# Softmax reciprocals regrouped through DRAM and by VectorE, with the heads normalised one product later

### What does this kernel compute?

```
h = relu(layernorm(x))                       # x: 8 x 1024 x 512
q, k, v = heads of h @ Wq.T, h @ Wk.T, h @ Wv.T   # 16 heads of 32
a = einsum('bhnd,bhmd->bhnm', q, k) * D ** -0.5 + (adj + adj)[:, None]
row_nonzero = any(a != 0, axis=-1)
p = softmax(where(row_nonzero, a, -inf)); p = where(isnan(p), 0, p)
o = einsum('bhnm,bhmd->bhnd', p, v)
y = x + o.transpose(0, 2, 1, 3).reshape(B, N, D) @ Wo.T
```

### What does the change do?

The reciprocals are no longer repeated before they are transposed. VectorE writes them once, 128 x 8 values, in an order with the head outside (`rec_one`). SyncE stores them to DRAM (4 KB) one slot after the product and loads them back one slot later in four transfers, one for each head, so that each band of 32 partitions holds the 8 values of its head for 32 rows (`rec_moved`). Each transfer moves 128 pieces of 8 bytes. In the burst of the next product VectorE transposes them in blocks of 32 x 32 with a broadcast read into `rec_rep`, and multiplies the heads by that. The two TensorE transposes and ScalarE's copy are gone. The heads alternate between two halves of the same PSUM bank; splitting and storing them come 8 slots later too. The last four products follow shorter schedules, the very last one without a delay, and two of the output pieces at the end stand two slots later.

```diff
-            pieces += pieces_of(b, OUT, run(at + 110, 3, 3) + run(at + 118, 3, 3) + run(at + 124, 2, 2) +
+            pieces += pieces_of(b, OUT, run(at + 110, 3, 3) + run(at + 118, 3, 3) + run(at + 126, 2) + run(at + 129, 1) +
                                 run(at + 131, 1, 1))
...
+PROMPT, LAST = PRODUCTS_ALL - NP // G, PRODUCTS_ALL - 1
...
+def rec_stored_at(u):
+    return [n for n in product_at(1, u) if n < LAST] + [n for n in product_at(0, u) if n == LAST]
+def moved_at(u):
+    return [n for n in product_at(2, u) if n < LAST] + [n for n in product_at(0, u) if n == LAST]
+def normalised_at(u):
+    return ([n for n in product_at(PAIR, u) if n < PROMPT] + [n for n in product_at(4, u) if PROMPT <= n < LAST] +
+            [n for n in product_at(0, u) if n == LAST])
...
-        heads_out, rec_out = ps[:, 6, 0:2 * P], ps[:, 6, 2 * P:4 * P]
+        heads_out = [ps[:, 6, 0:2 * P], ps[:, 6, 2 * P:4 * P]]
...
+        def rec_moves():
+            moved = rec_moved[:].rearrange("p (j t) -> p j t", j=ROWS4)
+            return [(moved[h * HD:(h + 1) * HD], rec_dram[:, 2 * h:2 * (h + 1)].rearrange("(j n) t -> n j t", n=HD)) for h in range(HPG)]
...
+            def store_rec(n):
+                sp.wait_ge(s_rec, n + 1)
+                if n:
+                    sp.wait_ge(s_moved, 16 * len(rec_moves()) * n)
+                sp.dma_start(rec_dram, rec_one[:]).then_inc(s_rst, 16)
+            def move_rec(n):
+                sp.wait_ge(s_rst, 16 * (n + 1))
+                if n:
+                    sp.wait_ge(s_rt, n)
+                for to, one in rec_moves():
+                    sp.dma_start(to, one).then_inc(s_moved, 16)
...
                 if u % HPG == 1 and u // HPG + 2 < TILES:
                     load_adj(u // HPG + 2)
+                for n in rec_stored_at(u):
+                    store_rec(n)
+                for n in moved_at(u):
+                    move_rec(n)
...
             def times_v(n):
-                if n:
-                    pe.wait_ge(s_norm, n)
+                if n >= 2:
+                    pe.wait_ge(s_norm, n - 1)
...
-            def turn_rec(n):
-                pe.wait_ge(s_rec, n + 1)
-                for j in range(2):
-                    mm = pe.transpose(rec_out[:, j * P:(j + 1) * P],
-                                      rec_rep[:, j * HPG:(j + 1) * HPG].rearrange("p h d -> p (h d)"), ident[:])
-                mm.then_inc(s_rt, 1)
...
-            def copy_rec(n):
-                act.wait_ge(s_rt, n + 1)
-                if n:
-                    act.wait_ge(s_olo, n)
-                act.copy(o_norm[:], rec_out).then_inc(s_rc, 1)
...
-                dve.tensor_tensor(rec_rep[:], nonzero[:].unsqueeze(2).to_broadcast([P, PAIR, HD]),
-                                  rec_sum[:].unsqueeze(2).to_broadcast([P, PAIR, HD]), ALU.mult).then_inc(s_rec, 1)
+                dve.tensor_tensor(rec_one[:].rearrange("p (h t) -> p t h", h=HPG), nonzero[:].rearrange("p (t h) -> p t h", h=HPG),
+                                  rec_sum[:].rearrange("p (t h) -> p t h", h=HPG), ALU.mult).then_inc(s_rec, 1)
+
+            def turn_rec(n):
+                dve.wait_ge(s_moved, 16 * len(rec_moves()) * (n + 1))
+                if n:
+                    dve.wait_ge(s_norm, n)
+                dve.transpose(rec_rep[:], rec_moved[:].unsqueeze(2).to_broadcast([P, PAIR, HD])).then_inc(s_rt, 1)
...
-                dve.wait_ge(s_rc, n + 1)
-                dve.tensor_tensor(o_norm[:], heads_out, o_norm[:], ALU.mult).then_inc(s_norm, 1)
+                dve.wait_ge(s_rt, n + 1)
+                if n:
+                    dve.wait_ge(s_olo, n)
+                dve.tensor_tensor(o_norm[:].rearrange("p (t j n) -> p t j n", t=2, j=ROWS4),
+                                  heads_out[n % 2].rearrange("p (t j n) -> p t j n", t=2, j=ROWS4),
+                                  rec_rep[:].rearrange("p (j t) n -> p t j n", t=2), ALU.mult).then_inc(s_norm, 1)
```

More of the change, by code:

```diff
@@ L173, in product_at, with heads_split_at @@
     return [n] if (u - slot) % PAIR == 0 and 0 <= n < PRODUCTS_ALL else []
+def rec_stored_at(u):
[5 more added lines that the diff above has]
+            [n for n in product_at(0, u) if n == LAST])
+def heads_split_at(u):
+    return ([n for n in product_at(PAIR + 2, u) if n < PROMPT] + [n for n in product_at(5, u) if PROMPT <= n < LAST] +
+            [n for n in product_at(1, u) if n == LAST])
 def unit(u):
@@ L198, in adj_attention_block @@
         o_split = nc.dram_tensor("o_split", [2, 2, G, P, N], F32, kind="Internal").ap()
+        rec_dram = nc.dram_tensor("rec_dram", [P, PAIR], F32, kind="Internal").ap()
         ident = sb("ident", [P, P])
@@ L231, in adj_attention_block @@
         rec_sum = sb("rec_sum", [P, PAIR])
+        rec_one = sb("rec_one", [P, PAIR])
+        rec_moved = sb("rec_moved", [P, PAIR])
         rec_rep = sb("rec_rep", [P, PAIR, HD])
@@ L271, in adj_attention_block @@
         s_rec, s_rstep = sem("rec_ready"), sem("rec_step")
-        s_rt, s_rc = sem("rec_turned"), sem("rec_copied")
+        s_rst = sem("rec_stored")
+        s_moved, s_rt = sem("rec_moved_to_heads"), sem("rec_turned")
         s_pv1, s_pv = sem("first_chunks_read"), sem("heads_ready")
@@ L547, in _ @@
                     next_weights(n, kind, x_of, i)
-                for n in product_at(6, u):
+                for n in product_at(PAIR + 6, u):
                     if n < DIRECT:
@@ L684, in _ @@
                     split(n, kind, g, i)
-                for n in product_at(2, u):
+                for n in heads_split_at(u):
                     heads_split(n)
@@ L741, in times_v @@
                     for h in range(HPG):
-                        mm = pe.matmul(ps[h * HD:(h + 1) * HD, 6, 0:2 * P],
+                        mm = pe.matmul(heads_out[n % 2][h * HD:(h + 1) * HD, :],
                                        v_sb[:, g // 2 % VH, c, (g % 2) * P + h * HD:(g % 2) * P + (h + 1) * HD],
@@ L864, in _ @@
                 for n, part, parts, kind, g, i in parts_at(u):
[L865 to L871, removed]
+                    piece(n, part, parts, kind, g, i)
         @block.scalar
@@ L949, in _ @@
                     copy_turned(w)
-                for n in product_at(0, u):
-                    copy_rec(n)
         @block.vector
@@ L1080, in _ @@
                     bias_and_max(w)
+                for n in normalised_at(u):
+                    if n < LAST:
+                        turn_rec(n)
                 for n in product_at(0, u):
@@ L1084, in _ @@
                     reciprocals(n)
+                    if n == LAST:
+                        turn_rec(n)
                 for xb, t in stats_at(u):
```

### What does the profiler show before the change?

How to read it: one execution, slowest core, us unless ns; L and a number is a source line. 1 busy time by engine, 2 the same in 40 slices (tenths; PEclk the granted TensorE clock), 3 DMA queues, 4 the chain that set the end, 5 groups by cost and what they waited for, 6 DMA issues and landing times.

```text
span 2714.8 us, 60459 instructions
## 1 busy us (share of the span) xinstructions
PE 2678.1 (99%) x23360; PEld 2160.1 (80%) x23360; DVE 2196.5 (81%) x4149; ACT 1991.5 (73%) x3545; POOL 734.0 (27%) x1062
## 2 busy tenths in 40 slices
PE   7999999999999999999999999999999999999998
PEld 6787788888878888888888788887887888878776
DVE  6888878878888888888788877887878888788886
ACT  5777777777777777777777777777777777777774
POOL 3413224222332223322232232323224132141100
PEclk9999999999999999999999999999999999999999
DMA  6966467695676865768657685677766677666662
GB/s 211 294 176 194 139 185 210 174 263 158 179 220 172 243 174 176 210 191 242 177 167 206 203 238 156 186 197 216 210 179 185 189 223 205 176 183 173 183 190 78
DMA packets 269980, 524.56 MB, mean 193 GB/s; under 512 B 21377, under 2 KB 109441, under 8 KB 267649
## 3 DMA queue, kind: packets, MB, share of 16 engines
q1 hardware_dynamic: 269696, 520.70, 67.6%
HBM read 399.51 MB, written 121.11 MB: 192 GB/s over the span
## 4 chain that ended last, share of the span: by engine, by line
PE 95%; DMA 1%; DVE 1%; ACT 1%; issue 1%; SPq 0%; POOL 0%; POOLq 0%; DVEq 0%
PE ps L727 32%; PE ps L717 17%; PE ps L742 17%; PE ps L780 13%; PE ps L791 7%; PE ps L816 7%; PE ps L752 2%; PE ps L804 1%; PE ps L799 1%; PE ps L840 1%; DMA q_stack<-q_split 0%; DMA o_in<-o_split 0%; DVE probT L973 0%; DVE prob L963 0%; ACT prob L880 0%
## 5 line engine op out<-in xcount | busy, mean ns | idle before, releaser
L963 DVE CUSTOM_DVE_ANT_0 prob<-ps,adj_sb 128x1024 f32<-128x1024 f32 x1024 | 1252.1, 1223 | 267.2 <-PE ps L717 256.4
L880 ACT ACTIVATE prob<-prob,neg_max 128x1024 f32<-128x1024 f32 x1024 | 1180.6, 1153 | 133.5 <-DVE neg_max L963 132.2
L727 PEld LDWEIGHTS ps<-ident,prob 128*128 128x128 f32 x8192 | 942.9, 140 | 173.8 <-issue 41.2
L727 PE MATMUL ps<-ident,prob 128*128 128x128 f32 x8192 | 1069.6, 273 | 9.7 <-ACT probT L889 4.5
L973 DVE COPY probT<-ps 128x512 f32<-128x512 f32 x1024 | 703.9, 687 | 197.5 <-PE ps L742 132.7
L889 ACT COPY probT<-ps 128x512 f32<-128x512 f32 x1024 | 598.1, 584 | 234.0 <-PE ps L727 132.6
L717 PE MATMUL ps<-k_stack,q_stack 128*128 128x512 f32 x2048 | 658.4, 402 | 2.8 <-DMA q_stack<-q_split 2.0
L742 PE MATMUL ps<-probT,v_sb 128*32 128x256 f32 x8192 | 468.6, 381 | 0.0
L780 PE MATMUL ps<-hT_hi,w_proj 128*128 128x512 f32 x1024 | 437.5, 433 | 0.0
L742 PEld LDWEIGHTS ps<-probT,v_sb 128*32 128x32 f32 x8192 | 253.1, 110 | 200.3 <-issue 46.4
L717 PEld LDWEIGHTS ps<-k_stack,q_stack 128*128 128x128 f32 x2048 | 356.3, 189 | 59.6 <-DVE neg_max L963 2.9
(11 more groups left out here) (86 smaller groups left out, 1738.2 us busy)
## 6 DMA issues: line engine op xcount, KB each, us to landing
adj_sb<-in_adj SPq DMA_DIRECT2D x256, 512.0 KB, 4.2
q_stack<-q_split SPq DMA_DIRECT2D x252, 256.0 KB, 6.2
k_stack<-k_split SPq DMA_DIRECT2D x124, 512.0 KB, 8.3
k_split<-kf SPq DMA_DIRECT2D x63, 512.0 KB, 5.4
q_split<-qf SPq DMA_DIRECT2D x63, 512.0 KB, 6.4
w_proj<-w_split SPq DMA_DIRECT2D x62, 512.0 KB, 5.6
o_split<-o_hl SPq DMA_DIRECT2D x120, 256.0 KB, 6.7
x_ln<-in_x SPq DMA_DIRECT2D x116, 256.0 KB, 6.1
```

What stands on the lines that cost most here:

```text
L727: mm = pe.transpose(ps[:, 4 + half, c * P:(c + 1) * P], prob[:, u % DEEP, (4 * half + c) * P:(4 * half + c + 1) * P], ident[:])
L880: act.activation(prob[:, u % DEEP, :], prob[:, u % DEEP, :], ACT.Exp, bias=neg_max[:, n % 2, u % PAIR:u % PAIR + 1], scale=-1.0, accum_out ...
L963: dve.tensor_tensor_reduce(prob[:, u % DEEP, :], ps[:, 2 * (u % 2):2 * (u % 2) + 2, :].rearrange("p h m -> p (h m)"), adj_sb[:, tile % 2, ...
```

### How fast was the old version?

| | |
|---|---|
| time, median of 3 runs | 2718.32 us (2715.86 to 2718.49) |
| the profiled execution: own time | 2716.93 us |
| its span in the trace | 2714.8 us |
| TensorE busy (matmuls) | 2678.1 us, 99% |
| VectorE busy | 2196.5 us, 81% |
| ScalarE busy | 1991.5 us, 73% |
| GpSimd busy | 734.0 us, 27% |
| share of TensorE in the chain that ended last | 95% |
| share of L752 in that chain | 2% |
| main DMA queue | 269696 packets, 520.70 MB, 67.6% of 16 engines |

### What did the forecast say?

TensorE was taken to bound the kernel: 2718 us, less 23 us for the removed transposes, plus about 4 us for small stalls and the end, gave about 2699 us, 8 times in 10 between 2686 and 2725 us.

### Did it help?

The kernel now needs 2.6% more time.

| | before | after |
|---|---|---|
| time, median | 2717.09 us (2715.86 to 2718.49) | 2786.98 us (2779.98 to 2793.61) |
| ratio to before | | 1.0257, 95% interval 1.0231 to 1.0283 |
| the profiled execution: own time, span | 2716.93 us, 2714.8 us | 2793.61 us, 2791.8 us |
| mean granted clock of TensorE | 0.999 | 0.985 |
| TensorE busy | 2678.1 us, 99% | 2688.6 us, 96% |

The account below looks back on a forecast made before the run.

Parts of the forecast that it names:

- TensorE bounds the kernel, and its transposes are on the path: TensorE hardly idles; the reciprocals' transposes lie on the path that sets the end, 0.37 us for each of 128 products, 47 us.
- The next matmul inherits the change of shape: After the 32-column matmuls, the next full-width work pays about 0.20 us of the 0.37 us, leaving 0.17 us a product, 22 us.
- VectorE and ScalarE cost nothing: Inside the burst, ScalarE loses a copy and VectorE gains a block transpose, sheltered by 3.59 us of TensorE work; counted as nothing.
- The q_stack rows go out some 7 us later: SyncE's wait for the store delays q_stack loads after a product, eating nearly all their four slots' slack; stalls 0 to 3 us.
- The end costs 1 to 4 us: At the very end, the last product's reciprocals make the round trip with nothing behind them, costing 1 to 4 us.
- The way to the other side: Small packets and blocked queue delay q_stack, k_stack, output loads: 1 to 2 us at 31 group changes, about 2735 us; slower 0.15.

### Why was the prediction wrong?

The main cause, first: in slot 26 (a slot is one unit's turn) of groups 0 and 3 SyncE, which issues its transfers in order, must wait for the 4 KB store of the reciprocals to land and then issue four loads before it issues the last two rows of q_stack (the queries) for the next group. At the change of group looked at they went out 11.2 us later than in the kernel before, and over the kernel TensorE waited for them 15 times, 63.9 us in all, and ran at half clock after 13 of these waits. Issued in slot 22 instead, ahead of the round trip and with nothing else altered, they let the same kernel run in 2700.96 us, 0.9945 of the kernel before, where the change as made takes 2786.98 us.

- **TensorE bounds the kernel, and its transposes are on the path.** Right. Without the transposes and without any transfer, so that the regrouping over the bands of 32 partitions is left out, the kernel takes 2696.53 us against 2714.26 us.
- **The next matmul inherits the change of shape, so that 0.17 to 0.22 us a product come back, 22 to 28 us (23 in the sum).** The mechanism held, and the size was a little high: in that kernel 17.7 us came back, 0.14 us a product. Where a product was looked at, the eight transposes behind it took 1.17 us in place of 1.04 us. The chain that ended last charged the reciprocals' transposes with 0.37 us. What a group is charged and what its removal gives back differ by what the next instruction takes over.
- **VectorE and ScalarE cost nothing, sheltered by the product's 3.59 us.** Nearly: TensorE's waits for the two copies grew from 6.0 to 10.2 us with the transfers left out.
- **The q_stack rows go out some 7 us later, which nearly eats their slack of about four slots, and the stalls are 0 to 3 us in all.** This step failed, in both its terms. The mechanism was right; the delay was 11.2 us and not 7 us, since the store's landing alone took 6.7 us, and the slack was far less than four slots (9 us at 2.3 us a slot). At the same change of group in the kernel before, the second of the two rows was issued at 1019.87 us, took 8.8 us to land, and was needed by the scores at 1031.93 us: 3.2 us of slack. In the changed kernel it was issued 11.2 us later but landed in 5.2 us, so that it came 7.6 us later, and TensorE waited 4.47 us; 15 waits of 4.3 us on average are 64 us. The forecast had read the issue at 1204.77 us, which is another load: two rows for the second half of the queries, in slot 1 of a group, ahead of the wait for the landing. I called a delay equal to the slack cheap, where a few microseconds of error in either is the whole result.
- **The price of a stall.** The forecast had no term beside its length, and that was wrong too. The changed kernel's span is 94.5 us longer than with the rows in slot 22; 63.9 us are waits, and the other 30.6 us, 2.0 us a wait, the half clock behind them: TensorE's busy time is 2688.6 us in the one and 2657.9 us in the other. The clock fell from 2.4 to 1.2 GHz where TensorE had stood still for 4.47 us, and in the kernel before, with nothing of the change but the same rows issued in slot 30 (2902.80 us, waits of 10.2 us), it cost 2.5 us a wait. The Trainium skill, "TensorE: Matmul & The Clock Gate", Part 1, says that the array's default state is throttled and that activity releases it; the trace agrees, with a granted clock of 0.50 right after the wait and 0.99 from 1070 us on, some 6 us of work later.
- **The end costs 1 to 4 us.** Right: from the start of the last product to the end it is 16.4 us before, and 18.5 us with the round trip and the rows in slot 22.
- **The way to the other side.** It named late q_stack loads behind a blocked queue, at 31 changes of group with 1 to 2 us each, 2735 us; by its own figures that is 31 to 62 us on top of 2699 us, 2730 to 2761 us. It was the right mechanism with the wrong price: 15 changes, since the others load their rows in slot 22, at 6.3 us each (94.5 us over 15) with the clock in it.

Small packets were not the cause. With all 92,160 of them and the q_stack rows issued in slot 22, TensorE has no wait for q_stack, and the main queue's packets take 68.5% of the engines' span against 67.8% with no round trip. With the store and SyncE's wait for it, but without the four loads (the regrouping is left out again), the kernel took 2713.78 us: most of the loss needs the whole block.

A 4 KB store is not short because it is small. At the end of the changed kernel, with nothing else in the queue, it landed in 1.75 us; the four loads behind it in 1.63 us. The Trainium skill, "DMA: Bandwidth & Descriptors", Anatomy of one DMA, gives for transfers that GpSimd issues a fixed cost of about 2.0 us beside the time for the bytes; SyncE's store in the empty queue took about as long. At the change of group looked at it took 6.7 us: when it was issued, five earlier transfers, 2 MB with the adj_sb load of 512 KB as the last, had not landed, and it landed 0.2 us after that last one. By the issue and landing times in the trace, of the 128 stores of the changed kernel half landed within 2.5 us, and the slowest took 8.1 us; where at most 0.6 MB issued before had not landed the median is 1.7 us, with 1.6 MB or more 5.8 us. The Trainium skill, "DMA: Bandwidth & Descriptors", Queues, rings and completion order, says that each DMA engine consumes the descriptors of one queue in ring order, which fits. So moving the round trip to the end of its slots, with the store one slot and the loads two slots later, helped little (2772.36 us): behind q_stack, k_stack and x_ln loads a store took 11.5 us, the median went from 2.5 to 6.6 us, and adj_sb and o_in came late in place of most of q_stack.

Not tried: to issue the round trip from another engine's queue.

### What carries over to other kernels?

Before a wait for a landing is put into a queue that issues in order, list every transfer that stands behind it until the next wait which was there anyway, and compare its slack with the whole block: the wait for the data, the landing in a loaded queue, and the issue time of what follows. The slack is that of the very load that stands behind, from its landing to its first use. The cheapest remedy is to move the load with the least slack ahead of the block, as four numbers in a table did here for 86 us. For a tensor engine that never idles, count an idle stretch of 4 us as 6 (waits of 4.3 us cost 2.0 us more each here), because of the clock behind it.

### What did the runs show of the hardware?

- The same 4 KB store landed after 1.75 us with nothing else in flight, after 6.7 us with 2 MB issued ahead of it that had not landed, and after 11.5 us with 2.5 MB.
- 92,160 more packets in the main queue, 720 a product, nearly all under 512 bytes, raised its share of the DMA engines from 67.8% to 68.5% only (the kernel without the round trip against the one with it and the q_stack rows in slot 22).
- After a wait of 4.5 us TensorE worked at a granted clock of 0.50 for about 6 us; the half clock cost 2.0 us a wait where the waits were 4.3 us on average, and 2.5 us where they were 10.2 us. Behind two waits of 1.6 and 3.0 us the clock stayed at 1.00, and in the profiled execution with 12.6 us in nine waits, eight of them of 1.6 us or less, its mean was 0.999.
- SyncE took 0.43 us by the median to issue each of the loads of 128 pieces of 8 bytes; the four took 1.7 us where the queue was free and 2.6 us at the change of group shown.
